# Loading x through GpSimd's queue instead of SyncE's in the state tiles, with a third buffer of v

## The diff under test

In tiles 2 to 5 of an odd core, and for the first two blocks of tile 6, the load of x is issued by GpSimd, in the slots of groups 2 and 4 of v, on semaphores of its own; `x_turn` of the state tiles no longer issues it. The turns of the third and fourth block of x stand behind group 3 of v instead of group 4. `s_v` has three buffers on all cores, and the silu of v waits for the turn three groups back. On even cores (`npre = 0`) only the buffers of v differ.

```diff
+    def x_by_pool(self, m):
+        return self.npre > 0 and 8 <= m < 4 * self.npre + 6
...
     def xsem(self, m):
-        return (f"x{self.xhome(m)}", 16 * len(self.xprev(m)) + 16)
+        n = len([i for i in self.xprev(m) if self.x_by_pool(i) == self.x_by_pool(m)])
+        if self.x_by_pool(m):
+            return (f"xp{self.xhome(m) // 2}", 32 * n + 32)
+        return (f"x{self.xhome(m)}", 16 * n + 16)
...
-    vp = [sb(f"s_v{i}", [128, TT]) for i in range(2)]
+    vp = [sb(f"s_v{i}", [128, TT]) for i in range(3)]
...
         def silu_v(u, j):
-            if a >= 2:
-                act.wait_ge(sem(f"vturn{(a - 2) % NR}"), 16 * ((a - 2) // NR + 1))
-            act.activation(out=vp[a % 2], in_=pR[p.bank[("conv", u, V_ + j)]],
+            if a >= 3:
+                act.wait_ge(sem(f"vturn{(a - 3) % NR}"), 16 * ((a - 3) // NR + 1))
+            act.activation(out=vp[a % 3], in_=pR[p.bank[("conv", u, V_ + j)]],
...
+        def x_load(m):                                   # gpsimd_program
+            if m >= 4 * NT:
+                return
+            pool.wait_ge(sem("v_norm"), p.xprev(m)[-1] + 1)
+            pool.dma_start(out=xhomes[p.xhome(m)], in_=xrow(m)).then_inc(sem(p.xsem(m)[0]), 16)
...
                 for i in range(8):
                     w_load(u, V_ + i)
                     if u == NPRE - 1:
                         wout_load(u, V_ + i, i)
+                    if i in (2, 4):
+                        x_load(p.xnext(4 * u + 2 + i))
+                        x_load(p.xnext(4 * u + 3 + i))
...
-        def x_turn(m):                                   # sync_program
+        def x_turn(m, load=True):
...
-            x_load(p.xnext(m))
+            if load:
+                x_load(p.xnext(m))
...
-                    if i in (1, 4):
-                        x_turn(m + (0 if i == 1 else 2))
-                        x_turn(m + (1 if i == 1 else 3))
+                    if i in (1, 3):
+                        x_turn(m + i - 1, False)
+                        x_turn(m + i, False)
```

More of the change, by code:

```diff
@@ L1796, in v_turn @@
                     sp.wait_ge(sem("pe_state"), a - NR + 1)
-            sp.dma_start_transpose(out=vt[a % NR], in_=vp[a % 2]).then_inc(sem(f"vturn{a % NR}"), 16)
+            sp.dma_start_transpose(out=vt[a % NR], in_=vp[a % 3]).then_inc(sem(f"vturn{a % NR}"), 16)
         def xr_load(u, c):
```

## The computation

```python
def _forward(x, W_qkv, conv_w, W_z, W_b, W_a, dt_bias, A_log, W_out):
    mixed = silu(causal_depthwise_conv(x @ W_qkv.T, conv_w))     # 4 taps
    q, k, v = split(mixed)                                       # 16 heads of 64
    z = x @ W_z.T
    beta = sigmoid(x @ W_b.T)
    g = -exp(A_log) * softplus(x @ W_a.T + dt_bias)
    q, k = l2norm(q) * 64 ** -0.5, l2norm(k)
    def step(S, inp):
        S = S * exp(g_t)
        S = S + outer(k_t, v_t * b_t)
        return S, q_t @ S
    out = scan(step, 0, ...)
    out = out * rsqrt(mean(out * out) + 1e-6) * silu(z)
    return out @ W_out.T

x = x + _forward(layernorm(x), ...)            # x: 4 x 4096 x 1024, f32
x = x + complex_ffn(layernorm(x), G1, G2, bias)
```

## The kernel as it stood

| what | before |
|---|---|
| median of 3 runs | 803.61 us (803.3 to 862.6) |
| profiled execution, its own time / span of its slowest core (core 3) | 801.38 / 799.7 us |
| spans of odd cores 1, 3, 5, 7 | 795.6, 799.7, 798.0, 798.5 us |
| spans of even cores 0, 2, 4, 6 | 765.7, 761.7, 765.9, 761.2 us |
| core 3, busy over the span: TensorE, VectorE, ScalarE, GpSimd | 83%, 51%, 45%, 15% |
| core 3, 170 to 250 us: TensorE busy, granted clock, DMA share | 73.4 of 80 us, 0.96, 0.61 |
| core 3, 250 to 330 us: the same | 59.2 of 80 us, 0.89, 0.93 |
| core 3, 330 to 410 us: the same | 67.2 of 80 us, 0.89, 0.93 |
| a step of v on TensorE in the chain at 284 us: projection, convolution, state | 1.83, 0.86, 0.24 us |

### Its profile

The page is one execution under the profiler, slowest core; times in us unless marked ns, Lnnn a source line. Parts: engine busy times, 40 slices in busy tenths (PEclk is TensorE's granted clock), DMA queues, the critical chain, the costliest instruction groups (busy, mean ns, idle before and its releaser), DMA issues.

```text
span 799.7 us, 16647 instructions; the slowest of 8 cores (761.2 to 799.7 us)
## 1 busy us (share of the span) xinstructions
PE 667.1 (83%) x4562; PEld 301.2 (38%) x4562; DVE 408.3 (51%) x871; ACT 359.1 (45%) x566; POOL 116.7 (15%) x198
## 2 busy tenths in 40 slices
PE   0699689789798798279989889997998999997566
PEld 0344334334243333034444434443444444443222
DVE  3477146046055155024576555578656356854375
ACT  1454165155164164035565567255446725654210
POOL 3110000000000001003333331133023112220000
PEclk9999999899899899589999999999999999999779
DMA  6999955955955959997999738275653925256014
GB/s 152 256 147 192 248 141 126 208 133 123 224 149 135 205 137 140 151 156 138 212 215 185 192 96 223 73 145 122 151 162 114 208 68 134 36 139 198 2 27 131
DMA packets 157425, 119.87 MB, mean 150 GB/s; under 512 B 120076, under 2 KB 121374, under 8 KB 157328
## 3 DMA queue, kind: packets, MB, share of 16 engines
q1 hardware_dynamic: 146384, 103.19, 55.7%
q0 software_dynamic: 10944, 15.53, 13.4%
HBM read 87.51 MB, written 15.32 MB: 129 GB/s over the span
## 4 chain that ended last, share of the span: by engine, by line
PE 49%; DMA 11%; ACT 10%; issue 10%; SPq 10%; DVE 8%; DVEq 1%; ACTq 0%
PE pRG L400 21%; PE pRG L414 10%; DMA s_vt<-s_v 6%; PE pRG L579 5%; PE pRG L546 5%; SPq L1777 4%; DMA s_kt<-s_k 3%; SPq L1797 2%; DMA s_lnxT<-s_ln 2%; ACT L817 2%; SPq L1747 1%; ACT s_v L817 1%; PE pO L498 1%; PE pA L463 1%; SPq L1786 1%
## 5 line engine op out<-in xcount | busy, mean ns | idle before, releaser
L400 PE MATMUL pRG<-s_lnxT,s_w 128*128 128x512 bf16 x1408 | 345.1, 390 | 2.6 <-ACT s_v L817 2.2
L400 PEld LDWEIGHTS pRG<-s_lnxT,s_w 128*128 128x128 bf16 x1408 | 131.0, 100 | 156.6 <-issue 19.4
L414 PE MATMUL pRG<-s_pre,s_diag 128*128 128x512 bf16 x608 | 159.9, 386 | 23.0 <-DVE s_pre L1116 14.2
L1116 DVE CAST s_pre<-pRG 128x512 bf16<-128x512 f32 x76 | 52.6, 692 | 152.7 <-PE pRG L400 152.2
L817 ACT ACTIVATE s_v<-pRG 128x512 bf16<-128x512 f32 x64 | 37.8, 597 | 124.8 <-DMA s_vt<-s_v 101.5
L414 PEld LDWEIGHTS pRG<-s_pre,s_diag 128*128 128x128 bf16 x608 | 56.6, 100 | 92.7 <-issue 36.6
L795 ACT CAST s_pre<-pRG 128x512 bf16<-128x512 f32 x76 | 44.3, 583 | 76.9 <-PE pRG L400 76.9
L1224 DVE TENSOR_TENSOR s_kt<-s_kt,s_ekT 128x512 bf16<-128x512 bf16 x64 | 41.6, 685 | 53.7 <-DMA s_kt<-s_k 52.8
L498 PE MATMUL pO<-s_vt,s_kt 128*64 128x64 bf16 x512 | 20.9, 205 | 42.4 <-DMA s_vt<-s_v 36.4
L805 ACT ACTIVATE s_k<-pRG 128x512 bf16<-128x512 f32 x64 | 38.2, 596 | 31.2 <-PE pRG L414 28.4
L1621 POOL TENSOR_SCALAR_AFFINE_SELECT s_dsb<-s_dsb 128x1024 bf16<-128x1024 bf16 x24 | 27.8, 1157 | 162.8 <-ACT s_dsb L890 162.8
(11 more groups left out here) (131 smaller groups left out, 738.3 us busy)
## 6 DMA issues: line engine op xcount, KB each, us to landing
s_w<-wscr SPq DMA_DIRECT2D x144, 256.0 KB, 3.5
s_x<-x SPq DMA_DIRECT2D x24, 512.0 KB, 6.1
s_xa<-x SPq DMA_DIRECT2D x20, 512.0 KB, 5.5
s_w<-wcat POOLq DMA_DIRECT2D x32, 256.0 KB, 7.6
wscr<-s_w SPq DMA_DIRECT2D x32, 256.0 KB, 7.9
y<-s_x SPq DMA_DIRECT2D x12, 512.0 KB, 2.9
s_eb<-escr POOLq DMA_DIRECT2D x12, 256.0 KB, 6.8
s_wout<-woutd POOLq DMA_DIRECT2D x8, 256.0 KB, 6.2
```

The source lines that it names most:

```text
L400: ins = pe.matmul(ps, wr[i % NW][:, chunk(dc)], lnxT[u % 2][:, dc, :], start=(dc == 0), stop=(dc == 7))
L414: ins = pe.matmul(ps, dg[:, cc, chunk(tap)], pre[:, i % NB, tap:tap + 512], start=(tap == 0), stop=(tap == 3))
L1116: dve.tensor_copy(out=pre[:, i % NB, 3:515], in_=pR[p.bank[(u, cc)]]).then_inc(sem("v_pre"), 1)
```

## Measured

New time over old: 0.9685, so faster.

The changed kernel takes 779.12 us (median of 4 runs, 774.89 to 780.31) against 803.88 us of the kernel before, measured in the same way: a ratio of 0.9685, 95% interval 0.9639 to 0.9731. It is 24.8 us faster. The profiled execution took 779.55 us. Some runs are slow on all cores of one die, at a lower granted clock (839.02 us in one of them, at 0.83 to 0.86), and the ratios leave them out.

What follows compares the result with a forecast made beforehand. The prediction took the odd cores, with TensorE held by turning of v in the state tiles, as the bound. Of 32.3 + 8.8 = 41 us of waits about half, 20 us, is recovered, giving 784 us, range 770 to 800.

Steps and rivals of the forecast that it cites:

- What bounds the kernel: Odd cores set the end, about 32 us behind the even ones; in their state tiles turning of v holds TensorE.
- The size: TensorE's waits in odd cores' state tiles, 32.3 us for v plus 8.8 for x: about half, 20 us, recovered.
- turning x earlier would help it little: State tiles: TensorE's 8.8 us wait for turned x gains little, as those turns still share the engines.
- The loop of silu, issue and landing: Turns of v: 0.61 + 1.18 + 5.99 make 7.8 us, 3.9 a group; third buffer gives 2.6, TensorE needs 2.9.
- The x load ahead of a turn: SyncE's queue: worst turn, 14.38 us, stood behind an x load; moving four loads per state tile frees turns of v.
- turns would still be slow beside the other transfers: State tiles: bytes stay, so at DMA share 0.93 a turn may take over 8.8 us and v still waits.
- The way to slower: Earlier x turns stop SyncE's queue, x loads run beside turns: 3 to 4 us lost in four tiles, 818 us; slower 0.07.

## Review

### Why the prediction was right

The main cause of the gain: in the state tiles the turns of v ran late, because with two buffers every silu of v waited for the turn two groups back, and since SyncE issues in a fixed order, the turns of x for the next tile, and of k, ran late behind them. With the third buffer alone the kernel took 780.82 us, a ratio of 0.9734 (0.9697 to 0.9771) to the kernel before, against 0.9685 (0.9639 to 0.9731) for the whole change: the last four state tiles of the odd cores came to 232.4 us, from 254.9, and the whole change to 231.4. On core 3 the buffer alone took TensorE's wait for turned x from 8.8 us to nothing, its waits for copies out of PSUM from 9.3 to 1.5, and its wait for v only from 32.3 to 29.3; its matmuls were busy 5.1 us less. It is not the only way to the gain: without the buffer, the loads of x on GpSimd's queue and the earlier turns of x together gave 0.9755 (0.965 to 0.986) and 234.5 us. The parts overlap, and whether the buffer or the other two win more is not settled by those intervals. Each alone, the loads gave 0.9867 and the earlier turns 0.9881.

- What bounds the kernel. The prediction said that the odd cores set the end and that the turning of v held TensorE in their state tiles. The odd cores came down from 799.7 to 778.0 us at the slowest, the even ones stayed at 758 to 764 us, and nearly all of it arose in the state tiles: 23.6 us on core 3, of which 20.9 are TensorE's idle time.
- The size, 20 us recovered, half of the waits of 32.3 us for v and 8.8 us for x. The kernel won 24.8 us. That the sum came so near is in part luck, for its terms did not come out. The wait for v fell only from 32.3 to 25.8 us on core 3, and by 2.0 to 4.6 us on the other odd cores. The wait for x fell from 8.8 us to nothing, where the prediction said that turning x earlier would help it little; with the earlier turns alone it was gone too. These two terms gave 15.3 us of the 23.6 us on core 3. The rest came from terms that the prediction left out: 6.7 of 9.3 us of waits for the next tile's first copies out of PSUM, and 2.7 us of matmuls that ran shorter.
- The loop of silu, issue and landing, 3.9 us a group with two buffers and 2.6 with three, against TensorE's 2.9. The sum counts the issue twice, since the landing of 5.99 us starts with the issue at 256.27: from there to the next issue in the loop, at 263.07, are 6.8 us, so 3.4 a group with two buffers and 2.3 with three. That leaves the comparison as it was. The buffer carries most of the gain, so it pointed the right way, and ScalarE's wait for turns fell from 92.3 to 40.7 us by the buffer alone. But the loop did not run through the tile at that pace. In each of the first three tiles of core 3 TensorE has one wait, for the turn of group 1 that is issued behind two turns of x, and it is there with two buffers (4.2 to 5.2 us) and with three (4.7 to 5.6). In the third of the tiles, what the buffer removes is the second round of waiting, in which the last silu of v came 7.0 us after the next tile had begun, and 0.7 after.
- The x load ahead of a turn. The 14.38 us turn was indeed behind such a load, and on core 3, with the loads alone moved to GpSimd's queue, the slowest turn of v in the last state tile took 9.4 us and the longest wait for v fell from 18.4 to 5.3 us. On core 1 the slowest turn stayed at 13.8 us, from 13.3. And the reading left something out: in the first three tiles of core 3, with the same loads ahead, no turn took over 6.1 us, and the fourth is the tile in which `wout` is loaded. With `wout` loaded one tile sooner in the kernel before, the long tile moved one forward, to 69 to 70 us, and the last was 56 to 58 us instead of 72 to 78. The gain is therefore uneven, which the prediction did not see: 8 to 19 of 22 to 25 us come from the last tile.
- That turns would still be slow beside the other transfers. They are: 6.9 and 10.1 us on the chain of work that ended last on core 3 after the change. This was the reason given for only half, and it agrees with v's wait hardly falling. The place in SyncE's order is a part of it: moving the turns of x one group later, behind group 1's turn of v, brought that wait to 17.4 to 21.7 us on the odd cores, but brought back waits for x and for copies, and the state tiles took 235.3 us instead of 231.4.
- The way to slower, SyncE held by the earlier turns of x until VectorE has normalised, and loads beside the turns. SyncE does wait for VectorE longer, 13.0 us on core 3 in place of 3.7, but with the third buffer alone and the turns in their old slots it was 14.0: SyncE comes there sooner, because it is less held up before (its waits for silus of v fell from 36.1 to 24.4 us with the buffer alone). With the earlier turns alone the kernel was faster, 0.9881. The loads beside the turns may have cost something: in the second of the four tiles of core 3 the slowest turn of v took 10.1 us after the change, 5.9 before and 5.9 with the buffer alone, and TensorE's wait there grew from 4.2 to 8.0 us. No run separates this.

### What to carry to other kernels

When one queue issues everything in a fixed order, the wait that a page shows at its consumer need not be the one that a change removes. Follow a late transfer to what stands behind it in the same order: here a buffer too few for v cost TensorE 3.0 us in its wait for v, and 16.6 us in its waits for the next tile's x and first copies. And where several parts of a change clear the same lateness, their single gains (2.7%, 1.3% and 1.2%) add up to more than the whole (3.2%), so none of them can be priced by taking it away from the whole: taking the buffer away costs 0.7% by the mean ratios, and alone it gives 2.7%.

### What the runs showed that had not been expected

A transposing DMA was slowest beside the loads of `wout`, wherever the loads of x were issued. The slowest turn of v in the last state tile took 11.2 to 14.4 us over the odd cores before, 12.1 to 15.0 with a third buffer alone, and 9.4 to 13.8 with the loads of x alone moved to GpSimd's queue; with `wout` loaded a tile sooner in the kernel before it took 4.8 to 5.6 us there, and 11.3 to 14.0 in the tile to which `wout` went.

TensorE's matmuls in the state tiles became shorter as some of its waits went: the same matmuls were busy for 204.8 us before and 199.7 us with the third buffer alone, where the mean granted clock of the four tiles was 0.91 and 0.94 of its upper level, 2.4 GHz. It is the matmuls behind a wait that run slower: before, the projection right after the wait of 4.55 us that ended at 262.50 took 3.59 us, at a granted clock of 0.50 (1.2 GHz) from 262.9 to 266.4, others of its kind 1.90. About 5 of the 23 us that the buffer won there came that way, and no sum of waits shows them. The idle time alone does not set it: with the earlier turns alone TensorE was idle for 33.5 us, with the buffer alone for 32.5, and yet the matmuls were busy for 204.6 us, at 0.93.
